# Order of the setup in a gated cross-attention and routed feed-forward kernel: side values, second statistics, output weights

## The edit

It makes six moves. (1) The side values are made in three parts, placed between other VectorE work: the rows after the bias copies, the upper and lower parts after `keys_low(0)`, the copies for the heads after `keys_low(1)`. (2) The two statistics of group 1 go after `keys_low(2)` and `keys_low(3)`. (3) TensorE's side products stand at the front of the sums for group 0's first tile too. (4) The first scores of each half wait for the lower parts of that half of the queries (`2 * (q + 1)`) rather than for all four. (5) The output weights (`wT` 3) are turned straight after the value weights (`wT` 2) and ahead of the values, on all engines; ScalarE normalises group 2 before it copies the values. (6) `sbank` swaps which pair of banks a number means, so that group 1's first scores wait for the first two of the last four setup uses.

```diff
-LATE = ([("wT", 2, c) for c in range(DC)] + [("v", b, 0) for b in range(BATCH)] + [("gw", 0, 0)]
-        + [("wT", 3, c) for c in range(DC)] + [("vb", r, part) for r in range(2) for part in range(2)])
+LATE = ([("wT", w, c) for w in (2, 3) for c in range(DC)] + [("v", b, 0) for b in range(BATCH)] + [("gw", 0, 0)]
+        + [("vb", r, part) for r in range(2) for part in range(2)])
...
-            return sc[(n // 2) % 2][:, n % 2, :]
+            return sc[(n // 2 + 1) % 2][:, n % 2, :]
...
                 for c in range(DC):
                     weight_copy(2, c)
+                for c in range(DC):
+                    weight_upper(3, c)
+                normalise_x()
                 for b in range(BATCH):
                     values_copy(b)
-                normalise_x()
-                for c in range(DC):
-                    weight_upper(3, c)
...
+            def second_stats(t):
+                if t == 0:
+                    dve.wait_ge(x_loaded[1], 16)
+                    dve.wait_ge(stats1, 4)
+                dve.bn_stats(st1[:, t, :], x_in[1][:, t, :]).then_inc(stats1, 1)
+                if t == 1:
+                    row_stats(1, st1, mv1, ve1, stats1, var1, scaled1)
...
+                side_rows_made()
                 for c in range(DC):
                     weight_lower(0, c)
                 xnT_lower(0)
                 xnT_lower(1)
-                for m in range(DC):
-                    keys_made(m)
-                    if m:
-                        keys_low(m - 1)
-                keys_low(DC - 1)
-                stats_of_x(1, (0, 1))
+                keys_made(0)
+                keys_made(1)
+                keys_low(0)
+                side_parts()
+                keys_made(2)
+                keys_low(1)
+                side_heads()
+                keys_made(3)
+                keys_low(2)
+                second_stats(0)
+                keys_low(3)
+                second_stats(1)
                 q_lower(0)
                 q_lower(1)
-                sides()
...
                 stats_of_x(2, (1, 0))
-                copied(gwT[:, :, :], lambda bank: bank[:, 0:DC * NE].rearrange("p (c e) -> p c e", c=DC), "gw")
                 for c in range(DC):
                     weight_lower(3, c)
+                copied(gwT[:, :, :], lambda bank: bank[:, 0:DC * NE].rearrange("p (c e) -> p c e", c=DC), "gw")
...
-                    if t == 0 and q == 0:
-                        pe.wait_ge(q_ready, g * 4 + 4)
-                        if is_fixed(I) and g == 0:
+                    if t == 0:
+                        pe.wait_ge(q_ready, g * 4 + 2 * (q + 1))
+                        if q == 0 and is_fixed(I) and g == 0:
                             pe.wait_ge(kb_done, DC)
                             pe.wait_ge(kb_hi, QH * DC)
                             pe.wait_ge(consts_made, POOL_CONSTS)
+                            pe.wait_ge(sides_made, 1)
                     if is_fixed(I) and g == 1 and t == 0:
                         for n in range(len(SETUP) - SETUP_BANKS, len(SETUP)):
-                            if n % SETUP_BANKS // 2 == q:
+                            if (n // 2 + 1) % 2 == q:
                                 wait_free(pe, n)
...
                     for mm in range(2):
                         m = 2 * q + mm
+                        pe.matmul(sc[q][:, mm, 0:QK], ones_r[:, :], bias_parts[:, batch, :],
+                                  start=True, stop=False, skip_group_check=True)
                         last = three(sc[q][:, mm, 0:QK], qT, KB, lambda z: z[:, m, t * P:(t + 1) * P],
-                                     lambda z: z[:, batch, m, :], sides_last, not sides_last)
+                                     lambda z: z[:, batch, m, :], False, True)
+                    last.then_inc(sc_full[q], 1)
...
-                for c in range(DC):
-                    set_up("wT", 2, c)
+                for w in (2, 3):
+                    for c in range(DC):
+                        set_up("wT", w, c)
                 for b in range(BATCH):
                     set_up("v", b)
                 set_up("gw")
-                for c in range(DC):
-                    set_up("wT", 3, c)
```

More of the change, by code:

```diff
@@ L1284, in stats_of_x, with side_rows_made @@
                 row_stats(g, st1, mv1, ve1, stats1, var1, scaled1)
-            def sides():
+            def second_stats(t):
[5 more added lines that the diff above has]
+                    row_stats(1, st1, mv1, ve1, stats1, var1, scaled1)
+            def side_rows_made():
                 dve.wait_ge(key_sides_loaded, 16 * N_KEY_SIDES)
@@ L1295, in sides, with side_parts @@
                     small(dve.tensor_scalar(bias[:, b, :], bias[:, b, :], keys[:, 0, b:b + 1], None, ALU.add))
+                small(dve.tensor_copy(both, bias[0:2, :, :]))
+            low = h2[0:2, 0, 0:BATCH * KEYS].rearrange("p (b k) -> p b k", b=BATCH)
+            both = bias_parts[0:2, :, 0:KEYS]
+            def side_parts():
                 dve.wait_ge(consts_made, 2)
-                low = h2[0:2, 0, 0:BATCH * KEYS].rearrange("p (b k) -> p b k", b=BATCH)
-                both = bias_parts[0:2, :, 0:KEYS]
-                small(dve.tensor_copy(both, bias[0:2, :, :]))
                 small(dve.tensor_tensor(low, bias[0:2, :, :], both.bitcast(F32), ALU.subtract))
@@ L1303, in sides, with side_heads @@
                 small(dve.scalar_tensor_tensor(both, low, ident[0:2, 1:2], both.bitcast(F32), ALU.mult, ALU.add))
+            def side_heads():
                 for hh in range(1, QH):
@@ L1898, in scores @@
                         pe.wait_ge(scores_ready, g * 4 + (2 * t + q - 1))
-                    sides_last = is_fixed(I) and g == 0 and t == 0
                     for mm in range(2):
                         m = 2 * q + mm
-                        if not sides_last:
-                            side_values(q, mm, False)
+                        pe.matmul(sc[q][:, mm, 0:QK], ones_r[:, :], bias_parts[:, batch, :],
+                                  start=True, stop=False, skip_group_check=True)
                         last = three(sc[q][:, mm, 0:QK], qT, KB, lambda z: z[:, m, t * P:(t + 1) * P],
-                                     lambda z: z[:, batch, m, :], sides_last, not sides_last)
[L1906 to L1917, removed]
+                                     lambda z: z[:, batch, m, :], False, True)
+                    last.then_inc(sc_full[q], 1)
                 def h2_t(j):
```

## The program it belongs to

```python
q = (layernorm(x) @ Wq.T + bq)                  # 16 heads of 32
k, v = split(ctx @ Wkv.T + bkv)                 # 77 keys per batch element
scores = einsum('bthd,bshd->bhts', q, k * scale) + fside[:, None, None, :] + pad   # pad: 0 or -inf
x = x + tanh(g_xattn) * ((softmax(scores) @ v) @ Wo.T + bo)
h = layernorm(x); e = argmax(h @ gate_w.T + gate_b)      # 8 experts, capacity 640
x = x + tanh(g_ffn) * top_prob * (relu(h @ w1[e] + b1[e]) @ w2[e] + b2[e])
```

## Baseline

| | |
|---|---|
| median of 3 runs | 1135.56 us (1134.93 to 1140.08) |
| profiled execution, its own time | 1142.1 us |
| its span | 1140.4 us |
| granted TensorE clock, mean | 0.981 |
| busy: TensorE, VectorE, ScalarE, GpSimd | 96%, 61%, 45%, 28% |
| chain that ended last: TensorE, issue, VectorE, ScalarE | 82%, 5%, 5%, 3% |
| TensorE busy, by 10 us from 20 to 60 us | 7.94, 8.53, 8.78, 8.94 us |

### One profiled run, no edit

How to read it: one execution, slowest core, us unless ns; L and a number is a source line. 1 busy time by engine, 2 the same in 40 slices (tenths; PEclk the granted TensorE clock), 3 DMA queues, 4 the chain that set the end, 5 groups by cost and what they waited for, 6 DMA issues and landing times.

```text
span 1140.4 us, 20421 instructions
## 1 busy us (share of the span) xinstructions
PE 1097.7 (96%) x6908; PEld 999.2 (88%) x6908; DVE 689.9 (61%) x1182; ACT 515.7 (45%) x788; POOL 318.1 (28%) x395
## 2 busy tenths in 40 slices
PE   6899999999999999899999999999999999999996
PEld 6689999999999998798889989988999999988895
DVE  4477878887877886644466633366634453346673
ACT  5555555566656555422335523235333323333551
POOL 5345666666666666510001000010000010001000
PEclk9899999999999999979999999999999999999999
DMA  9841222222222211135227452236442233225640
GB/s 334 301 148 56 86 73 84 74 75 85 77 74 75 79 65 64 45 108 198 76 97 253 155 178 75 75 100 228 148 151 75 75 130 117 75 76 192 210 137 17
DMA packets 66364, 135.18 MB, mean 119 GB/s; under 512 B 4059, under 2 KB 4201, under 8 KB 66213
## 3 DMA queue, kind: packets, MB, share of 16 engines
q1 hardware_dynamic: 61317, 120.31, 30.9%
q0 software_dynamic: 4720, 12.83, 3.0%
q10 hardware_dynamic: 176, 0.07, 0.0%
HBM read 101.42 MB, written 34.49 MB: 119 GB/s over the span
## 4 chain that ended last, share of the span: by engine, by line
PE 82%; issue 5%; DVE 5%; ACT 3%; POOL 2%; DMA 1%; ACTq 0%; SPq 0%; POOLq 0%; DVEq 0%
PE sc L1851 13%; PE sc L1853 12%; PE sc L1852 12%; PE acc L1851 10%; PE acc L1853 10%; PE acc L1852 10%; PE tp L1877 3%; PE sc L1916 1%; PE tp L1851 1%; PE tp L1852 1%; PE tp L1853 1%; PE sc L1858 1%; PE tp L1962 1%; PE tp L2164 1%; PE tp L1928 1%
## 5 line engine op out<-in xcount | busy, mean ns | idle before, releaser
L1171 ACT ACTIVATE hid<-sc,b1T 128x320 f32<-128x320 f32 (+2 forms) x169 | 88.3, 524 | 311.6 <-PE sc L1853 245.5
L879 POOL DMA_INDIRECT out_dram<-xr x27 | 27.0, 998 | 608.6 <-DVE xr L1751 602.8
L1688 DVE CAST hidT1h<-hid 128x256 fp32r<-128x256 f32 (+2 forms) x64 | 24.7, 385 | 140.0 <-ACT hid L1171 133.8
L722 POOL TENSOR_TENSOR s<-s,rden 128x1232 f32<-128x1232 f32 x32 | 72.0, 2252 | 53.9 <-DVE rden L1433 53.8
L967 ACT ACTIVATE PTh<-tp 128x512 fp32r<-128x512 f32 x80 | 47.2, 593 | 81.5 <-PE tp L1877 81.3
L713 POOL TENSOR_TENSOR s<-s,mx 128x1232 f32<-128x1232 f32 x32 | 72.3, 2263 | 41.8 <-DVE mx L1384 41.7
L1851 PE MATMUL acc<-xnTl,WqTh 128*128 128x256 f32 x256 | 74.8, 292 | 0.4 <-DVE xnTl L1441 0.4
L1852 PE MATMUL acc<-xnTh,WqTl 128*128 128x256 f32 x256 | 72.4, 283 | 0.0
L1853 PE MATMUL acc<-xnTh,WqTh 128*128 128x256 f32 x256 | 72.3, 282 | 0.0
L1377 DVE TENSOR_TENSOR PTl<-tp,PTh 128x512 fp32r<-128x512 f32 x80 | 54.4, 689 | 27.9 <-ACT PTh L967 26.5
L1688 DVE CAST hidT0h<-hid 128x256 fp32r<-128x256 f32 (+2 forms) x64 | 24.7, 387 | 73.2 <-ACT hid L1171 73.2
(11 more groups left out here) (297 smaller groups left out, 3634.0 us busy)
## 6 DMA issues: line engine op xcount, KB each, us to landing
raw_w<-in_L_ffn_w_dram SPq DMA_DIRECT2D x64, 1024.0 KB, 6.9
dispatched_rows<-row SPq DMA_DIRECT2D x1, 10320.0 KB, 33.9
xr<-dispatched_rows SPq DMA_DIRECT2D x7, 1290.0 KB, 7.9
x_in<-in_x_dram SPq DMA_DIRECT2D x17, 512.0 KB, 4.9
out_dram<-row SPq DMA_DIRECT2D x16, 512.0 KB, 2.8
row<-in_x_dram SPq DMA_DIRECT2D x15, 512.0 KB, 3.7
raw_w<-in_L_xattn_Wkv_w_dram SPq DMA_DIRECT2D x2, 1024.0 KB, 9.0
b2b<-in_L_ffn_b_dram SPq DMA_DIRECT2D x8, 256.0 KB, 4.5
```

The costliest lines, as they stand in the source:

```text
L722: pool.tensor_tensor(st, st, rden[p][:, t, :].unsqueeze(2).to_broadcast([P, HEADS, KEYS]), ALU.mult).then_inc(p_ready, 1)
L879: pool.indirect_dma_start(out_flat, bass.IndirectOffsetOnAxis(ap=xr[odd][:, b, C_TOK:C_TOK + 1].bitcast(I32), axis=0), xr[odd][:, b, 0:D], ...
L1171: act.activation(dst, up_out(j, k, h, alone), ACT.Relu, bias=b1T[:, bass.ds(col + j, 1)]).then_inc(hid_made, 2 // parts_of(k))
L1688: dve.tensor_copy(hi, hid_of(j, k)).then_inc(hid_hi, 1)
```

## A guess before measuring

No engine full in the setup: a VectorE, ScalarE and TensorE chain sets its time; behind 62 us mostly TensorE. 4.7 + 1.4 + 0.7 = 6.8 us off 1135.6 us gives 1128.8 us, range 1124.5 to 1133.5 us.

## Measured

New time over old: 0.9945, so faster.

| | before | after |
|---|---|---|
| median of 7 runs each, side by side | 1140.08 us (1134.93 to 1141.84) | 1132.81 us (1129.29 to 1135.28) |
| ratio after / before | | 0.9945, 95% interval 0.9929 to 0.9962 |
| profiled execution, its span | 1140.4 us | 1127.4 us |
| granted TensorE clock, mean | 0.981 | 0.990 |
| busy: TensorE, VectorE, ScalarE, GpSimd | 96%, 61%, 45%, 28% | 96%, 62%, 46%, 28% |

The kernel became faster by 0.55% (0.38 to 0.71%), which at 1140 us is 6.3 us (4.3 to 8.1 us). The forecast gain was 6.8 us, the forecast time 1128.8 us.

The account below looks back on a forecast made before the run.

Parts of the forecast that it names:

- the wait for the last block value: Ahead of group 1's first scores at 61.72 us: the 0.93 us wait shrinks by about 0.7 us.
- the first stretch: Setup up to the start of group 1's queries at 38.05 us: 3.7 us from waits plus about 1 us from clock, 4.7 us.
- The base: Whole kernel before the change: 1135.6 us, from which the forecast gain of 6.8 us was subtracted.
- the term for waits: Up to the first scores at 32.70 us: side-value wait goes, normalising ends about 0.6 us earlier; scores come 3.7 us earlier.
- First stretch: the clock: Behind the first scores, at granted clock 0.70: if shorter waits keep it up, about 1 us more saved by 38.05 us.
- Second stretch: From group 1's queries to its first scores: about 1.4 us from turning output weights earlier, 0.7 us from a shorter wait.
- The slower case: Queries and value products: gaps move the lower clock there, about 9 us more, 1138 us; chance of over 0.5% slower 0.05.

## Review

### Why the kernel became faster by what it did, and where the forecast was off

The main cause is the shorter chain of waits in the setup: the first scores of group 1, where the steady bodies begin, start at 55.74 us instead of 61.72 us, and 61.11 us in a second trace of the kernel before. That is 5.4 to 6.0 us, and the timed gain is 6.3 us (ratio 0.9945, 0.9929 to 0.9962). About 4.5 us of it are the order itself: 2.0 us at the queries of group 1, with the clock the same, 1.4 us by turning the output weights earlier and 1.2 us by the bank swap. The other 0.9 to 1.45 us are a lower granted clock that both traces of the old kernel show in the setup and that of the new one does not.

The timed runs agree with this division. Among runs with the same mean granted clock of 0.987 the old kernel took 1136.3 to 1137.4 us (three runs), the new one 1132.1 and 1133.2 us, and a variant of the new one in which only GpSimd starts its first key products later, run beside the old kernel, 1131.4 to 1133.5 us (five runs): some 4 us remain where the clock is equal. The rest goes with the clock, 0.987 on the mean of the new kernel's runs against 0.985 in 38 runs of the old one.

From group 1's first scores to the end, the traces with the whole change, or all but the swap, took 1071 to 1072 us and those with the old order 1073 to 1079 us, so nothing of the gain was given back. The old kernel's own two traces differ there by 6.1 us, so a gain of the change behind the setup is not shown.

**The mechanism was forecast rightly in the main.** The forecast had the side values leave the path of the first scores, the turning of the output weights leave the path of the block values, and the wait for the last block value shrink. All three happened. The gain was forecast at 6.8 us; that the timed 6.3 us came so near is in part luck, since the first stretch gave 2.9 to 3.45 us of its 4.7 us and the swap 0.5 us more than was put down for it. With the order of the output weights and the bank swap alone the kernel ran at a ratio of 0.9974 (0.9952 to 0.9996), with the rest of the change alone at 0.9960 (0.9933 to 0.9986).

**The base was off.** The forecast time of 1128.8 us was 6.8 us under the 1135.56 us of three runs. The times of those three stand among the seven of the old kernel that the changed one is compared with, whose median is 1140.08 us; 25 and 13 later runs gave 1138.17 and 1138.6 us. So the changed kernel came to 1132.81 us, 4.0 us above the forecast time and only 2.75 us under the forecast's base, though the gain over the old kernel was nearly as forecast. The step that failed is taking the three runs' median as the level: single executions of the old kernel took from 1133.3 to 1145.5 us. Nor do this base and the waits fit together: the waits were read from an execution of 1142.1 us.

**First stretch: the term for waits was too large.** The forecast let ScalarE take the first scores 3.7 us earlier, since its wait of 3.12 us for the side values would go and normalising would start and end 0.6 us earlier. The wait went, but the scores were taken only 2.3 us earlier (32.70 to 30.44 us), 2.0 us at the same clock (32.47 to 30.44 us). The step that failed is the assumption that small VectorE instructions fit into the holes between the keys at their old durations; GpSimd stands nowhere in the forecast. Those holes are where GpSimd multiplies the keys: the scaling took 1.23 us instead of 0.29, the three copies 1.74 instead of 0.76, a subtraction 0.96 instead of 0.31, 2.6 us more in all; the last round of keys started 1.8 us later, and normalising 0.95 us later instead of earlier. With GpSimd held back until the side values were made, scaling and copies fell to 0.29 and 0.75 us, but two subtractions of the keys rose to 1.09 and 1.04 us, and the first scores were taken at 30.24 us: the meeting is the cause of the long instructions, and moving it from some of them to others gained 0.2 us. No run took the meeting away altogether, so how much of the missing 1.7 us it accounts for is not shown. The Trainium skill, in "SBUF — State Buffer" under "Who interferes with whom", states that copies, casts and scalings in VectorE's two-port modes, and any VectorE instruction with two SBUF inputs beside a GpSimd instruction that reads SBUF, contend for a port pair that GpSimd needs, and that the one that comes second stands still until the first is done. The trace agrees: the scaling ended 0.10 us after GpSimd's product and the subtractions 0.18 to 0.19 us after theirs. In which mode the scaling and the copies ran, no run shows.

**First stretch: the clock.** The forecast put 1 us on the scores of the old kernel at a granted clock of 0.70. With TensorE given idle work in the old kernel's waits, the clock stayed at 1.00 there and the queries of group 1 started at 36.60 us instead of 38.05 us: 1.45 us, and 0.9 us against a second trace of the old kernel (37.52 us). Waits 2.0 us and clock 0.9 to 1.45 us make the 2.9 to 3.45 us by which the queries came earlier; 4.7 us had been forecast. The clock is not tied to the order alone: with the side values and statistics moved but the output weights and banks as before, it was 0.80 from 28 to 36 us and the queries started at 35.89 us, 1.3 us behind the whole change. Nor does it always cost: with the output weights and banks alone moved it was 0.79, but the slow stretch stood ahead of the wait for the side values, and the queries started at 36.44 us. How often each order meets the lower clock is not settled by the eight traces, one or two of each kernel.

**Second stretch: right for the order, low for the swap.** The order of the output weights was forecast to gain 1.4 us and gained 1.37 us (with the swap put back, queries to first scores took 22.30 us, before 23.67 us). The wait for the last block value was forecast to shrink by 0.7 us; the swap gained 1.16 us (22.30 to 21.14 us), of which 0.93 us are the wait, which went altogether; the other 0.2 us are the end of TensorE's last transposes (0.60 us long), 0.36 us behind whose start the scores now begin.

**The slower case did not come.** The forecast named the lower clock falling on queries and value products as the way to 1138 us; after the change both ran at 1.00 in the trace, so the 9 us that it put on this stay untested.

### What to carry to other kernels

A hole in VectorE's timeline is worth less than its length where GpSimd works through it: before an instruction is costed at its old duration, look at which instructions of GpSimd lie over its new place, and whether a trace shows its kind waiting beside them (here scalings, copies and subtractions of two SBUF tiles did, statistics did not). When a wait is one of a chain, price it to the point where the steady part begins (here group 1's first scores); here nothing was given back behind it. A forecast time needs a base that is known more closely than the gain; here a gain of 6 us stood on a median that moved by 4.5 us with four more runs. And where executions differ by their clock, compare those with the same mean clock: that left some 4 of the 6 us to the order.

### What the runs showed of the hardware that was not expected

An instruction on 2 partitions by 154 elements (0.29 us by itself) stood for 1.23 us beside a GpSimd product of 128 x 616, so its own size does not protect it; a bn_stats of 128 x 512 beside such a product kept its 0.69 us.

TensorE stood still for 2.06 us ahead of the first scores in both traces of the kernel before and for 2.41 us in the one after. In the first trace of before the granted clock fell to 0.50, the 1.2 GHz level, about 1 us later; in the second it stayed at 1.00 until about 33 us; after the change it did not fall there at all. With only the output weights and banks moved, after the same 2.06 us, and with only the side values and statistics moved, after 2.38 us, it fell as the first scores began. The same idle time ahead thus had different ends. With idle work put into the waits, it stayed at 1.00 from 28 to 36 us; in that trace it fell at about 58 us, some 2 us after a wait of 1.06 us that ended at 55.95 us.
